# One of 64 exponential blocks per image moved to VectorE, and three steps' transposes moved off TensorE, in a fused ViT block

**Profile.** How to read it: one execution, slowest core, us unless ns; L and a number is a source line. 1 busy time by engine, 2 the same in 40 slices (tenths; PEclk the granted TensorE clock), 3 DMA queues, 4 the chain that set the end, 5 groups by cost and what they waited for, 6 DMA issues and landing times.

```text
span 1126.9 us, 21746 instructions
## 1 busy us (share of the span) xinstructions
PE 1085.0 (96%) x7803; PEld 318.5 (28%) x7804; DVE 623.1 (55%) x1765; ACT 1026.1 (91%) x1127; POOL 130.8 (12%) x137
## 2 busy tenths in 40 slices
PE   3499999999999999999999999999999999999998
PEld 3122222222222222222222222222222222233333
DVE  8423464646463737364646455464656442467866
ACT  1299999999999999999999999999999999976564
POOL 3304011111111010101010101010111101000000
PEclk9899999999999999999999999999999999999999
DMA  2523131314141414242323223231313147039894
GB/s 55 129 58 69 48 90 44 92 35 115 31 113 37 106 45 105 46 104 46 97 53 95 56 80 70 66 83 58 85 45 78 37 102 189 15 110 250 226 272 140
DMA packets 73794, 100.78 MB, mean 89 GB/s; under 512 B 17276, under 2 KB 30076, under 8 KB 73660
## 3 DMA queue, kind: packets, MB, share of 16 engines
q1 hardware_dynamic: 71404, 98.73, 34.5%
q10 hardware_dynamic: 1776, 0.24, 0.1%
q0 software_dynamic: 480, 0.06, 0.1%
HBM read 57.67 MB, written 40.37 MB: 87 GB/s over the span
## 4 chain that ended last, share of the span: by engine, by line
PE 80%; ACT 10%; issue 6%; DVE 3%; DMA 0%; ACTq 0%; POOL 0%; DVEq 0%; POOLq 0%
PE psum L1655 37%; PE psum L1639 21%; ACT probs L1371 10%; PE psum L1708 5%; PE psum L1732 5%; PE psum L744 2%; PE psum L748 1%; PE psum L732 1%; PE psum L768 1%; PE psum L773 1%; PE psum L1718 1%; PE psum L738 1%; PE psum L754 1%; PE psum L1729 0%; PE psum L778 0%
## 5 line engine op out<-in xcount | busy, mean ns | idle before, releaser
L1371 ACT ACTIVATE probs<-psum 128x1024 f32<-128x1024 f32 x1024 | 941.1, 1245 | 26.3 <-PE psum L1639 26.3
L1655 PE MATMUL psum<-probs,VA 128*32 128x512 f32 x4096 | 546.8, 606 | 1.9 <-ACT probs L1371 0.4
L1639 PE MATMUL psum<-QA,KA 54*128 54x512 bf16 x2048 | 331.6, 385 | 8.8 <-issue 4.0
L1639 PEld LDWEIGHTS psum<-QA,KA 54*128 54x128 bf16 x2048 | 81.9, 93 | 484.8 <-ACT probs L1371 446.7
L1443 DVE STREAM_TRANSPOSE oT<-psum 128x512 f32<-128x512 f32 x64 | 45.9, 717 | 202.1 <-PE psum L1655 201.6
L1655 PEld LDWEIGHTS psum<-probs,VA 128*32 128x32 f32 x4096 | 81.8, 108 | 151.9 <-issue 130.9
L1406 ACT ACTIVATE probs<-psum,b 128x1024 f32<-128x1024 f32 x64 | 68.1, 1111 | 37.4 <-PE psum L1708 37.2
L1708 PE MATMUL psum<-m_x,w 64*128 64x512 f32 x256 | 61.2, 593 | 0.2
L1732 PE MATMUL psum<-probs,w 128*64 128x512 f32 x240 | 57.3, 598 | 0.0
L1310 POOL TENSOR_TENSOR p_rstd<-p_ve,neg_half 128x8 f32<-128x8 f32 x16 | 32.9, 2056 | 207.2 <-DVE p_ve L469 207.2
L636 DVE TENSOR_TENSOR h<-psum,H_all 128x512 f32<-128x512 f32 x16 | 11.1, 691 | 80.9 <-PE psum L768 80.9
(11 more groups left out here) (180 smaller groups left out, 812.9 us busy)
## 6 DMA issues: line engine op xcount, KB each, us to landing
H_all<-comb_d SPq DMA_DIRECT2D x64, 256.0 KB, 5.6
QA<-q_parts_d SPq DMA_DIRECT2D x64, 192.0 KB
KA<-k_parts_d SPq DMA_DIRECT2D x64, 192.0 KB
q_parts_d<-qk_parts SPq DMA_DIRECT2D x32, 192.0 KB, 2.5
k_parts_d<-qk_parts SPq DMA_DIRECT2D x32, 192.0 KB, 2.7
xT<-in_xT SPq DMA_DIRECT2D x16, 256.0 KB, 2.7
q_parts_d<-qk_parts SPq DMA_DIRECT2D x32, 128.0 KB, 2.6
k_parts_d<-qk_parts SPq DMA_DIRECT2D x32, 128.0 KB, 2.5
```

Of the source, the lines that this page charges most:

```text
L1371: nc.scalar.activation(probs[:, k % PROB_BUFS, :], score_buf(buf_of(k)), ACT.Exp).then_inc(exped, 1)
L1639: last = pe.matmul(score_buf(buf_of(k))[:, (g % 2) * BANK:(g % 2 + 1) * BANK], KA[rows_of(h, SCORE_ROWS), h // 2, jt * P:(jt + 1) * P], QA ...
L1655: last = pe.matmul(o_acc[32 * g:32 * g + 32, :], VA[:, jt, h, :], probs[:, k % PROB_BUFS, (g % 2) * BANK:(g % 2 + 1) * BANK], start=(jt == ...
```

**Timings so far.**

| what | value |
|---|---|
| time, median of 3 (lowest to highest) | 1129.27 us (1128.31 to 1130.02) |
| profiled execution: time, span | 1128.95 us, 1126.9 us |
| busy: TensorE (PE) | 1085.0 us (96%) |
| busy: ScalarE (ACT) | 1026.1 us (91%) |
| busy: VectorE (DVE) | 623.1 us (55%) |
| busy: GpSimd (POOL) | 130.8 us (12%) |
| first and last start of an attention exponential | 48.4 us, 989.7 us |
| mean granted TensorE clock | 0.995 |

**Task.**

```python
h = patches @ W.T + b + pos_embed                       # (16, 1024, 64)
x = layernorm(h)
q, k, v = heads(x @ Wq + bq), heads(x @ Wk + bk), heads(x @ Wv + bv)   # 8 heads of 8
scores = einsum('bihd,bjhd->bhij', q, k) / sqrt(8) + col_bias          # col_bias from edge_attr, edge_index
h = h + merge(softmax(scores) @ v) @ Wo + bo
t = layernorm(h)
probs = softmax(t @ router_w.T)                          # 8 experts
combine = top 2 of probs, divided by their sum, else 0
h = h + t + sum_e combine[:, e] * (gelu(t @ w1[e] + b1[e]) @ w2[e] + b2[e])
```

**Patch.** In each image, of quad 15 only the first block goes to ScalarE (63 blocks instead of 64). The two score products of its second block (heads 2 and 3 of the group) are written one after the other into `aux` in slots 0 and 1; VectorE scales each by log2(e), clips it and copies it to SBUF, and computes the exponential in nine passes over 128x1024: rounding, a polynomial of degree 5 of the fraction, an integer shift that builds the power of two, and their product. The passes stand in slots 2 to 13, the value product of quad 15 reads the result in slot 17. The TensorE transposes of the normalised tokens are gone (those of the first two images stay): VectorE turns 32x32 blocks, and a store and a load through DRAM put them in place. The router's products have the weights as the stationary operand, at 32 columns, four products instead of eight, and VectorE turns the result. The slots are set anew, the score buffers go round in plain order, the stores of the combine weights are one instead of four, and the experts' loads of these weights read rows of 128 values instead of 512.

```diff
-BLOCKS = 2 * QUADS
+SIDE_QUADS = (15,)
+EXPS = [(q, half) for q in range(QUADS) for half in range(2) if not (half and q in SIDE_QUADS)]
+BLOCKS = len(EXPS)
...
-AUX_SLOTS = {0: ("qk0", 0), 2: ("qk0", 1), 4: ("out_proj", 0), 6: ("out_proj", 1), 8: ("qk1", 0), 10: ("qk1", 1),
-             12: ("post_t", 0), 14: ("router", 0), 16: ("router", 1), 18: ("sq", 0), 19: ("embed", 0), 22: ("embed", 1),
-             24: ("v", 0), 26: ("v", 1), 28: ("combine_t", 0), 30: ("norm_t", 0)}
+AUX_SLOTS = {0: ("side_0", 0), 1: ("side_1", 0), 2: ("qk0", 0), 4: ("qk0", 1), 5: ("out_proj", 0), 7: ("out_proj",
+             1), 10: ("qk1", 0), 12: ("qk1", 1), 16: ("sq", 0), 18: ("router", 0), 21: ("embed", 0), 23:
+             ("embed", 1), 26: ("v", 0), 28: ("v", 1), 30: ("combine_t", 0)}
+PASS_SLOTS = {2: (0,), 3: (1,), 4: (2,), 5: (3,), 6: (4,), 8: (5,), 10: (6,), 11: (7,), 13: (8,)}
-CENTRE_SLOT, SCALE_SLOT, SPLIT_SLOT, SHIFT_SLOT, LEAD_SLOT, NORM_SLOT = 6, 10, 13, 20, 23, 28
+CENTRE_SLOT, SCALE_SLOT, SPLIT_SLOT, SHIFT_SLOT, LEAD_SLOT, NORM_SLOT = 8, 10, 14, 20, 24, 25
...
+            def side_step(step, b, filled):
+                i = SIDE.index(step)
+                n = SIDES * b + i // 2
+                v.wait_ge(aux_filled, filled)
+                if n and i % 2 == 0:
+                    v.wait_ge(side_done, n)
+                    alone(v)
+                v.tensor_scalar(side_y[:, i % 2 * BANK:(i % 2 + 1) * BANK], aux, LOG2E, LOWEST_POWER, ALU.mult,
+                                ALU.max).then_inc(aux_drained, 1)
+
+            def side_pass(b, n):
...
+                if n == 0:
+                    last = v.tensor_scalar(side_n[:, :], y, 1.0, ROUNDER, ALU.mult, ALU.add)
+                elif n == 1:
+                    last = v.scalar_tensor_tensor(side_f[:, :], side_n[:, :], ROUNDER, y, ALU.subtract, ALU.subtract)
+                elif n == 2:
+                    last = v.tensor_scalar(side_p[:, :], side_f[:, :], POWER_TERMS[5], POWER_TERMS[4], ALU.mult, ALU.add)
+                elif n == 3:
+                    last = v.tensor_tensor(side_p[:, :], side_p[:, :], side_f[:, :], ALU.mult)
+                elif n < 7:
+                    last = v.scalar_tensor_tensor(side_p[:, :], side_p[:, :], POWER_TERMS[7 - n], side_f[:, :], ALU.add, ALU.mult)
+                elif n == 7:
+                    last = v.tensor_scalar(y.bitcast(I32), side_n[:, :].bitcast(I32), 23, None, ALU.logical_shift_left)
+                else:
+                    last = v.scalar_tensor_tensor(side_n[:, :], side_p[:, :], POWER_TERMS[0], y, ALU.add, ALU.mult)
+                last.then_inc(side_chain if n < SIDE_CHAIN else side_done, 1)
...
-                elif step == "post_t":
-                    pe.wait_ge(x2_made, n + 1)
-                    alone(pe)
-                    for c in range(NCH // 2):
-                        last = pe.transpose(aux[:, c * P:(c + 1) * P],
-                                            x2[:, c, :, :].rearrange("p t d -> p (t d)"), ident[:, :])
...
+                elif step in SIDE:
...
+                    last = pe.matmul(aux, KA[rows, h // 2, jt * P:(jt + 1) * P],
+                                     QA[rows, h // 2, ih * BANK:(ih + 1) * BANK], start=True, stop=True)
...
-                    for c in chunks:
-                        last = pe.matmul(aux[:, 2 * NX * c:2 * NX * (c + 1)], x2T[:, c * P:(c + 1) * P],
-                                         w_router[:, :, :].rearrange("p t e -> p (t e)"), start=True, stop=True)
+                    pe.wait_ge(x2_loaded, 16 * (n + 1))
+                    for a in range(QUARTERS):
+                        last = pe.matmul(aux[32 * a:32 * a + ROUTER_ROWS, 0:P], w_router[:, :],
+                                         x2T[:, a * P:(a + 1) * P], start=True, stop=True)
...
+            def turn_normal(n):
...
+                v.transpose(xnB[:, :], blocks).then_inc(xn_turned, 1)
...
+            def store_normal(n):
+                sp.wait_ge(xn_turned, n - 1)
+                for a in range(QUARTERS):
+                    sp.dma_start(xn_d[n].rearrange("(g k) (a n) -> a k g n", k=32, a=QUARTERS)[a],
+                                 xnB[32 * a:32 * a + 32, :].rearrange("k (g n) -> k g n", g=4)
+                                 ).then_inc(xn_stored, 16)
+
+            def load_normal(n):
+                sp.wait_ge(xn_stored, 16 * QUARTERS * (n - 1))
...
+                sp.dma_start(xnT[:, n % 2, :], xn_d[n]).then_inc(xn_loaded, 16)
...
                 def values(b, q):
-                    pe.wait_ge(exped, BLOCKS * b + 2 * q + 2)
+                    pe.wait_ge(exped, exps_through(b, q))
...
+                    if q in SIDE_QUADS:
+                        pe.wait_ge(side_done, SIDES * b + SIDE_QUADS.index(q) + 1)
...
+                        aside = g >= 2 and q in SIDE_QUADS
+                        weights = side_n[:, cols] if aside else probs[:, exp_at(b, q, g // 2) % PROB_BUFS, cols]
...
-                        sp.dma_start(wgt_rows[i][D * e:D * e + D, :].rearrange("p (t n) -> p t n", t=2),
-                                     comb_d[b].rearrange("t (e n) -> e t n", e=NX)[2 * m + e].partition_broadcast(D)).then_inc(rows_spread[i], 16)
+                        sp.dma_start(wgt_rows[i][D * e:D * e + D, :].rearrange("p (g n) -> p g n", n=P),
+                                     comb_d[b].rearrange("t (a e n) -> e (t a) n", a=QUARTERS, e=NX)[2 * m + e].partition_broadcast(D)).then_inc(rows_spread[i], 16)
```

More of the change, by code:

```diff
@@ L41 @@
 QUADS = 2 * 2 * NCH
-BLOCKS = 2 * QUADS
+SIDE_QUADS = (15,)
+SIDES = len(SIDE_QUADS)
+EXPS = [(q, half) for q in range(QUADS) for half in range(2) if not (half and q in SIDE_QUADS)]
+EXP_OF = {place: k for k, place in enumerate(EXPS)}
+BLOCKS = len(EXPS)
+HALF_BLOCKS = EXP_OF[QUADS // 2, 0]
 GROUPS = 4
@@ L68 @@
 COMB_COPIES = ((0, 24), (24, 48), (48, 64))
-POST_UNITS = {2: "out_proj", 12: "post_t", 16: "router", 32: "combine_t"}
+POST_UNITS = {2: "out_proj", 16: "router", 32: "combine_t"}
 STATS_UNITS = {4: range(NCH // 2), 5: range(NCH // 2, NCH)}
@@ L86 @@
 SMALLEST = 2.0 ** -126
+LOG2E, LOWEST_POWER = 1.4426950408889634, -126.0
+ROUNDER = 1.5 * 2.0 ** 23 + 127.0
+POWER_TERMS = (1.0000000716547632, -0.6931469670642797, 0.24022119723443014, -0.055507132741090856,
+               0.009675541356334305, -0.0013276471850117745)
 SECOND = 64
@@ L102, in step_of @@
     step, part = AUX_SLOTS[slot]
-    image = b + (2 if step in LEAD else 1 if step in PREP else -1)
+    image = b + (2 if step in LEAD else 1 if step in PREP else 0 if step in SIDE else -1)
     return (step, part, image) if 0 <= image < NB else None
@@ L140, in attention @@
     q_parts_d, k_parts_d, fb_d = (scratch[k] for k in ("q_parts", "k_parts", "fb"))
-    x2_d, cT_d, h2_d = scratch["x2"], scratch["cT"], scratch["h2"]
+    x2_d, cT_d, h2_d, xn_d = (scratch[k] for k in ("x2", "cT", "h2", "xn"))
     comb_d = scratch["comb"]
@@ L242, in score_buf, with exp_at, exps_through, values_before @@
             return psum[:, 2 * BANK * i:2 * BANK * (i + 1)]
[L244 to L250, removed]
+        def exp_at(b, q, half):
+            return BLOCKS * b + EXP_OF[q, half]
+        def exps_through(b, q):
+            return exp_at(b, q, 0 if q in SIDE_QUADS else 1) + 1
+        def values_before(n):
+            return QUADS * (n // BLOCKS) + EXPS[n % BLOCKS][0] + 1
         o_acc = psum[:, 6 * BANK:7 * BANK]
@@ L282, in attention @@
         xn_made = sem("xn_made")
+        xn_turned = sem("xn_turned")
+        xn_stored = sem("xn_stored")
+        xn_loaded = sem("xn_loaded")
         parts_ready = sem("parts_ready")
@@ L376, in store_x2, with load_x2 @@
             def store_x2(bq):
-                sp.dma_start(x2_d[bq, :, :], x2T[:, :]).then_inc(x2_stored, 16)
+                sp.wait_ge(x2_turned, bq + 1)
+                for a in range(QUARTERS):
+                    sp.dma_start(x2_d[bq].rearrange("(g k) (a n) -> a k g n", k=32, a=QUARTERS)[a],
+                                 x2B[32 * a:32 * a + 32, :].rearrange("k (g n) -> k g n", g=4)
+                                 ).then_inc(x2_stored, 16)
+            def load_x2(bq):
+                sp.wait_ge(x2_stored, 16 * QUARTERS * (bq + 1))
+                if bq:
+                    sp.wait_ge(aux_filled, aux_count(bq, "router"))
+                sp.dma_start(x2T[:, :], x2_d[bq]).then_inc(x2_loaded, 16)
             def store_tokens(bq):
@@ L503, in lead_step @@
                 else:
-                    v.tensor_copy(in_columns(xnT[:, :]), in_tokens(bank)).then_inc(free, 1)
+                    v.tensor_copy(in_columns(xnT[:, n % 2, :]), in_tokens(bank)).then_inc(free, 1)
             def normalise(n):
@@ L511, in normalise @@
                                 ALU.mult).then_inc(xn_made, 1)
+            def turn_normal(n):
+                blocks = xn[:, :, :, :].rearrange("p c t d -> p (c t d)")
+                halves = blocks.rearrange("p (t h c k) -> p t c h k", t=2, h=2, c=NCH // 2)
```

(89 more changed lines are left out.)

162 lines of the change are left out of this document (95 added, 67 removed).

**Forecast.** The prediction took ScalarE to set the pace in attention, with TensorE nearly as full and busy throughout the last stage. Sum: 1129.3 - 14.8 - 1 + 1.5 = 1115.0 us, range 1111.5 to 1123.

**After the run.** New time over old: 0.9961, so close to no change.

The kernel after takes 1124.09 us (median of 6, 1123.35 to 1125.15) against 1129.1 us before (6 runs): the ratio is 0.9961, 95% interval 0.9951 to 0.9971. It is faster by 5.0 us, where 14.3 us were forecast.

What follows compares the result with a forecast made beforehand.

Steps and rivals of the forecast that it cites:

- That ScalarE bounds the kernel: Attention stage: ScalarE sets the pace, busy 61.00 of 61.00 us, with exponentials of 0.92 us a block and no idle time before any.
- The 14.8 us for 16 blocks taken from ScalarE: Attention on ScalarE: one block in 64 removed, 16 x 0.92 = 14.8 us saved, all on the path.
- That TensorE stays behind ScalarE on average: Attention on TensorE: about 1.8 us less work in an image, two lone score products included, so it stays behind ScalarE.
- An average slack: TensorE in attention: nearly as full as ScalarE, its 60.95 us hiding waits for score buffers; slack estimated at 1 us an image.
- eight router products before: Router on TensorE: eight products take 1.2 us in an image, most of which the change removes.
- nine passes at 9.4 us and two evacuations at 1.4 us in an image: Work added to VectorE: nine passes over 128x1024 at 0.7 or 1.2 us each, some 9.4 us, and two evacuations, 1.4 us.
- The forecast's 44 us of 58: VectorE's load in attention: its 32 us become 44 of 58, not the limit on average.
- The allowance of 1.5 us for stops that the score buffers don't absorb: Whole kernel: 1.5 us in all added for stalls that the three score buffers don't absorb.
- a VectorE that is nearly full in slots 0 to 13: VectorE nearly full in slots 0 to 13, also emptying the value bank; late VectorE or xn load: 1144 us, slower at 0.09.
- a load that arrives "narrowly" in time: DRAM round trip of xn, the turned tokens: should land before TensorE wants it, narrowly; late load or VectorE: 1144 us.
- four stores issued in 1.80 us: Stores' issue time, 1.80 us for four, from which the DRAM round trips were expected to land before TensorE wants them.
- The 1 us to be gained in the experts' stage: Last stage, TensorE busy 44.00 of 44.00 us: the same steps removed from the last image give about 1 us.

**Why the prediction was wrong.**

The forecast was 1115.0 us; the kernel takes 1124.09 us. Faster was right, the size was not.

**The main cause.** The saving on ScalarE is there in full, but about 11.3 of its 14.7 us are lost in short stops of TensorE, at a few fixed places of an image, each longer than TensorE's lead in score buffers there. One is the load of the turned tokens, late in half of the images: SyncE issues it last, behind the stores of the combine weights and of the finished tokens (h2), 4.5 to 7.1 us after its data are ready. With the load moved ahead of those stores the kernel took 1119.6 us. The other is the value bank, which VectorE begins to empty 1.05 us late in slot 17 (an image has 32 slots, one for each quad). VectorE is full there with the passes and the splitting of q and k, and the change had also moved the square step from slot 18 to slot 16, ahead of that emptying. With six operations of the square step, 0.14 us each, moved behind the emptying the kernel took 1120.0 us. With both edits, and the centring of the tokens put behind the emptying in slot 9 as well, it took 1113.02 us.

**That ScalarE bounds the kernel: right.** It sets the pace at 917 ns a block before and after. With the stops removed an image takes 57.88 us, 58.80 less one block. The Trainium skill (ScalarE: Activation LUTs, "Step-by-step: what each stage is for") states a throughput of one element per cycle and lane, 0.833 ns each. An estimate from that page is 0.853 us for 1,024 elements, and the measured 0.917 us lies 0.06 above it.

**The 14.8 us for 16 blocks taken from ScalarE: right,** 16 x 0.917 = 14.7. ScalarE's busy time shows it only with the stops removed, where it falls from 1026.1 to 1011.5 us; in the kernel after it is 1015.6, since an exponential that waits counts as busy for part of the wait.

**That TensorE stays behind ScalarE on average: right, but not enough.** With the stops mended ScalarE has no idle time in a stretch of 60 us. An average slack, which the forecast put at 1 us in an image, does not help at a place where TensorE stands for 0.74 or 0.87 us in one piece, since its lead there is smaller than that: a stop of 0.74 us cost ScalarE 0.33 us in each of 14 images. The forecast, and the description of the change, count eight router products before and four after. The code has four in both, and the trace has two records for each; what fell is their time, from 1.2 to 0.43 us of TensorE in an image.

**What VectorE pays, nine passes at 9.4 us and two evacuations at 1.4 us in an image: right in sum.** The passes came to 9.3 us, at 0.65 to 0.68 us with constants alone and 1.21 to 1.25 with two tensors, and VectorE's busy time rose by 175.8 us, 11.0 in an image, where these terms make 10.8. The forecast's 44 us of 58 were more than the terms give: 32.41 of 61 us are 31.2 in an image of 58.8, and 10.8 more are 42. Measured were 44.14 of 60 us, 42.9 in an image of 58.3.

**The allowance of 1.5 us for stops that the score buffers don't absorb: the step that failed.** It measured 11.3 us in the attention stage. The forecast named both causes, a VectorE that is nearly full in slots 0 to 13 and a load that arrives "narrowly" in time, and worked out a price for neither. VectorE's was sought in slots 0 to 13 and costs most in slot 17, where no pass stands: the last pass, the splitting (1.9 us) and the square step follow each other without a break, and the emptying comes behind them. It cost 4.6 us, and the emptying in slot 9 another 0.6 to 0.9. The load, which was to land before TensorE wants it, cost 5.9 us with its echoes. Its time was worked out from four stores issued in 1.80 us. That holds for the stores of h2 in all 16 images of the kernel before, but in the kernel after they took 1.9 to 2.2 us in ten images and 2.9 to 3.4 in six. Five of these six have such a load behind them, and in all five it was late. Where the stores took 1.9 to 2.1 us the load was mostly just in time, by 0.03 to 0.19 us.

**The two halves of the change.** With the side block taken out again and all the rest left in, the turns through DRAM above all, the kernel took 1137.29 us (ratio to the kernel before 1.0068). So the rest by itself is a loss, with 11.0 us of the load's wait in its trace; the side block more than pays for it. Whether the side block would do as well without the rest, in the kernel before, was not run.

**The 1 us to be gained in the experts' stage: not settled.** It was 0.9 in the two profiled executions, 135.6 to 134.7 us. But the four other kernels of this case, whose code for that stage is the one of the kernel after, took 134.7, 136.3, 137.3 and 138.1 us in theirs, so 0.9 us is within what one execution differs from another. VectorE now waits there for the weight rows, whose loads went from 256.0 KB in 5.6 to 7.1 us to landing when their rows became 128 values. The line of the page's DMA issues for these loads (KB each, median us to landing) in the kernel after:

```profile
H_all<-comb_d SPq DMA_DIRECT2D x64, 256.0 KB, 7.1
```

VectorE's waits for them in that stage (us in total, times, longest):

```profile
DVE probs L1673 <- DMA H_all<-comb_d: 14.0, 9, 2.6
```

In this execution the waits did not reach TensorE, whose stops in that stage come to 0.7 us before and 0.9 after. What the shorter rows cost by themselves was not tried.

**What to carry to other kernels.**

When one engine sets the pace and another feeds it through a few buffers, don't weigh the feeder by its average slack. Go through each point where it waits for a third engine or a load, and compare the delay with the lead at that point; here stops of up to 1.1 us at three places of an image took three quarters of the gain. An in-order queue delays a ready load by everything ahead of it, and an in-order VectorE delays the emptying of a bank in the same way, so what the feeder waits for goes first: three moves of lines were worth 11 us. And a wait that the profile puts down to one engine may be another's: moving six operations on VectorE took away 10 us of TensorE's waits that stood under ScalarE's name.

**What the runs showed of the hardware.**

The same four stores of 64 KB issued in 1.9 to 2.2 us in ten images of the kernel after and in 2.9 to 3.4 us in six. In each of the six, a transfer of 16 KB on the queue that the profile calls "q8 instruction" begins 1.4 to 1.5 us after the first store is issued, while they are still being issued; in the ten there is none. Over the six traces of this case, 45 groups of four such stores took more than 2.5 us to issue, and 44 of them have such a transfer; of the 201 faster ones four do, and there it begins in the last 0.2 us. That SyncE stands still until its next instructions are loaded would fit. It is argued from this coincidence, and no run was made to test it.

A store and a load each have their own delay: the four stores of the turned tokens took a median of 1.8 us each from issue to landing, and the load behind them 2.9. The Trainium skill (DMA: Bandwidth & Descriptors, "Anatomy of one DMA — SWDGE (gpsimd) path") puts about 2.0 us of a transfer that GpSimd issues on set-up and completion, beside the time for its bytes. The stores here were issued by SyncE and go by another path, and their 1.8 us in all lie a little below that figure. With the load issued directly behind the stores, 5.7 to 7.4 us passed from the first store's issue to the load's landing.
